# Similarity pairs of a graph layer taken in threes: norm products, pairs, and the items of the second product regrouped on TensorE

## The chip, the cores and the metric

One core of a Trainium2 chip runs the whole program. The metric is the device time of one execution in microseconds. The three timed executions of the kernel before took 2888.17, 2887.94 and 2880.52 us (median 2887.94). One further execution was profiled, and took 2876.98 us.

## The reference

N = 8192 nodes, D = 128. `h` is the layer-normed and rectified input. What matters here is the search for the four nearest rows of `z` and the second product:

```python
z = leaky_relu(lap_mul(A, h) @ W1 + b1, 0.1)
sq = sum(z * z, -1)
d2 = maximum(sq[:, None] + sq[None, :] - 2.0 * (z @ z.T), 0)
S = exp(-sqrt(d2 + 1e-10) / 2)
S = where(ranks < 4, S, 0)            # four largest of each row are kept
A2 = S + A
out = lap_mul(A2, h) @ W2 + b2        # lap_mul scales by 1/sqrt(row sum) on both sides
return x + out
```

## The kernel before, in words

The kernel has no planner: each engine's program is written out by hand, and semaphores order them. Four stretches follow each other: the first product with the adjacency matrix and its row sums, the second half of that product with `z` made from it, the search over `z @ z.T`, and the tail (the rest of the second product, the gathered neighbours, the output).

The change lies in the search. It runs over T = 64 tiles of 128 rows, and for each over NP = 8 pairs; a pair is 1024 columns, two halves of 512. `g = t * NP + p` counts the 512 pairs through. A pair lives in one of three PSUM buffers, `zz[g % 3]`, and takes these steps:

- TensorE writes minus half the squared norms of the columns into each half with a norm product (line 1157): two rows of the array are used, at row 0, 32, 64 or 96 according to `32 * (k % 4)`, where k is the half's number in the tile. It may begin once pair g - 3 was copied out of the buffer (`wait_zz`). Norms are issued four at a time, for two pairs, ahead of every even pair.
- Six products (lines 1162 to 1164: high by high, high by low, low by high, for each half) are added; the last one raises `zz_ready`.
- ScalarE copies the pair into the row buffer `v` (line 564, `copy_v`), which raises `v_copied`. `v` holds two tiles of rows, and the copy of a tile's first pair waits until VectorE has searched the tile two before (`top_found`).
- When all eight pairs of a tile were copied, VectorE finds the eight largest (MAX8, line 936) and their places (FIND_INDEX8, line 942).

Between the pairs stand the items of the second product, 384 in all. From pair 96 on (FIRST = 12 tiles) each pair has one item behind it, but for every 25th (16 pairs have none), so that the last item belongs to pair 495. An item is three products (lines 1138 to 1140), which raise `item_done`. What they read is prepared three items ahead (LEAD = 3): SP loads the 256 KB of an item into `ringS`, ScalarE makes its high part (`high`, line 571), and GpSimd makes its low part (`low`, line 717). High and low parts lie in rings of HL = 4 places, and ScalarE's program for a pair with item i is, in this order, the copy of the pair, whatever else stands at that pair, and the high part of item i + 3, with this wait ahead of it:

```python
if i >= HL:
    act.wait_ge(item_done, i - HL + 1)      # here i is the item that is prepared
act.activation(itH[:, i % HL], ringS[:, i % RS], ACT.Copy).then_inc(hi_ready, 1)
```

What else stands at certain pairs of ScalarE: `similar` (root, exponent, a table load; pair 2 of tiles 9, 17, ..., 57), `degree_root` (pair 6 of the same tiles), `scale_stage` (pairs 1 and 5 of tiles 10, 18, ..., 58) and `split_stage` (six pairs). GpSimd, at pair 4 of tiles 8, 16, ..., 56, waits until VectorE has searched all tiles before that one, and copies their places (line 727) ahead of the low part that follows. VectorE adds each finished group of eight items into `acc` (lines 970 and 973) ahead of a tile's search.

TensorE's order of four norms, pair, item, pair, item, stands in the last lines of the part that the change touches (the loop from line 1147); nothing in the other engines' programs is changed.

Of the kernel before, what the change touches and what calls it, by code (L numbers as in the profile page):

```python
# [12 lines left out]
P = 128  # L13
# [4 lines left out]
W = 512  # L18
# [21 lines left out]
def gnn_kernel(nc, x, at, W1, b1, W2, b2, out):  # L40
    C = at.shape[0]
    N = C * W
    T = N // P
# [5 lines left out]
    NP = N // ZP  # L49
# [8 lines left out]
    with ctx:  # L58
        def sb(name, shape, dt=F32, at_=ctx):
            return at_.enter_context(nc.sbuf_tensor(name, shape, dt))  # L60

        def sem(name):
            return ctx.enter_context(nc.semaphore(name))
# [3 lines left out]
        negones = sb("negones", [P, P], F32R)  # L67
# [50 lines left out]
        sqrow = sb("sqrow", [P, C // 4, W], F32R)  # L118
# [18 lines left out]
        zTH = sb("zTH", [P, N], F32R)  # L137
        zTL = sb("zTL", [P, N], F32R)
# [4 lines left out]
        zz = [ctx.enter_context(nc.psum_tensor(f"zz{i}", [P, ZP], F32)) for i in range(3)]  # L143
# [52 lines left out]
        zz_ready = sem("zz_ready")  # L196
        v_copied = sem("v_copied")
# [111 lines left out]
        def items_at(t, p):  # L309
            return [item_after[t * NP + p]] if t * NP + p in item_after else []  # L310
# [14 lines left out]
        for c in range(2 * SMALL // C):  # L325
            need = (c // 2) * (GI * C) + (c % 2) * JT
            g = pair_of[max(need - LEAD, 0)] - (4 if c == 0 else 2 if c == 1 else 0)
# [711 lines left out]
        def _(pe):  # L1039
# [13 lines left out]
            for ib in range(C):  # L1053
# [5 lines left out]
                for s in range(JT):  # L1059
                    for r in range(JT):  # L1060
                        last = pe.matmul(rs_bank[ib % 2][:, s:s + 1], sums[:, ib % 2, r * W + s * P:r * W + (s + 1) * P],
                                         one[:, 0:1], start=r == 0, stop=r == JT - 1)
# [66 lines left out]
            def multiply(i):  # L1129
                gi, u = divmod(i, GI)  # L1130
                b, ib = group_of(gi)
                if u == 0 and gi >= 2:
                    pe.wait_ge(acc_added, gi - 1)
                if ib == 0 and u % JT == 0:
                    pe.wait_ge(hsl_ready, 2 * b + u // JT + 1)
                pe.wait_ge(lo_ready, i + 1)
                dst = ab[gi % 2][:, :]
                pe.matmul(dst, hsH[:, u], itH[:, i % HL], start=u == 0, stop=False)
                pe.matmul(dst, hsH[:, u], itL[:, i % HL], start=False, stop=False)
                pe.matmul(dst, hsL[:, u], itH[:, i % HL], start=False, stop=u == GI - 1).then_inc(item_done, 1)  # L1140

            pe.wait_ge(zl_ready, C)
            def wait_zz(g):
                if g >= 3:
                    pe.wait_ge(v_copied, g - 2)

            pe.wait_ge(sqrow_in, 16 * 8)
            for t in range(T):
                mine = slice(t * P, (t + 1) * P)
                for p in range(NP):  # L1150
                    g = t * NP + p
                    if p % 2 == 0:
                        for k in range(2 * p, 2 * p + 4):
                            if k % 2 == 0:
                                wait_zz(t * NP + k // 2)
                            q = 32 * (k % 4)
                            pe.matmul(zz[(t * NP + k // 2) % 3][:, (k % 2) * W:(k % 2 + 1) * W], negones[q:q + 2, :],
                                      sqrow[q:q + 2, k // 4], start=True, stop=False)
                    for k in (2 * p, 2 * p + 1):
                        dst = zz[g % 3][:, (k % 2) * W:(k % 2 + 1) * W]  # L1160
                        cols = slice(k * W, (k + 1) * W)
                        pe.matmul(dst, zTH[:, mine], zTH[:, cols], start=False, stop=False)  # L1162
                        pe.matmul(dst, zTH[:, mine], zTL[:, cols], start=False, stop=False)  # L1163
                        last = pe.matmul(dst, zTL[:, mine], zTH[:, cols], start=False, stop=True)  # L1164
                    last.then_inc(zz_ready, 1)
                    for i in items_at(t, p):
                        multiply(i)

            def tail_tile(tn):
# [89 lines left out]
```

## Time and profile before

| what | before |
|---|---|
| timed executions, median (lowest to highest) | 2887.94 us (2880.52 to 2888.17) |
| profiled execution, its own time | 2876.98 us |
| its span | 2875.1 us |
| mean granted TensorE clock | 0.953 |
| TensorE busy | 2628.8 us (91%) |
| VectorE busy | 2486.4 us (86%) |
| ScalarE busy | 1534.4 us (53%) |
| GpSimd busy | 918.2 us (32%) |

The span runs from the first to the last instruction. The search goes from about 1146 us to about 2375 us of it. Busy shares are means over stretches with different limits; a matmul is recorded longer than it holds the engine, because successive ones overlap, so that the distance between starts is what counts. Times are microseconds from the span's start.

### The profile page before, as it was taken

The numbers are of one execution on the slowest core, as the hardware profiler recorded it, in microseconds if no ns is written. First come the engines' busy times: TensorE is split into PE (matmuls) and PEld (weight loads), VectorE is DVE, ScalarE is ACT, GpSimd is POOL, SyncE is SP. The second block draws the span as 40 slices with busy tenths as digits, with TensorE's granted clock in tenths as the row PEclk, the third lists the DMA queues.
The fourth block names the chain that finished last, engine by engine and source line by source line (L and its number), as shares of the span: only waits on it lengthen the run. The fifth ranks groups of instructions, "written<-read, shape, count | busy, mean of one in ns | idle before, by whom it ended". The sixth has DMA issues, their size and how long they took to land. (4 is left out here: it accounts for less than half of the span.)

```text
span 2875.1 us, 30313 instructions
## 1 busy us (share of the span) xinstructions
PE 2628.8 (91%) x10760; PEld 1831.3 (64%) x10760; DVE 2486.4 (86%) x1502; ACT 1534.4 (53%) x2292; POOL 918.2 (32%) x741
## 2 busy tenths in 40 slices
PE   1468899999899997988999999999999989999998
PEld 1234444544587775665777677777777756878877
DVE  7898989676488996899999999989999996878887
ACT  1211200000477775445676666666666746878876
POOL 0000000000000000001555555546555516888883
PEclk9677899999899998998999999999999999999999
DMA  9999999987599993001333333323332349999997
GB/s 402 421 422 412 422 421 407 361 312 286 202 358 354 350 350 134 19 0 37 109 120 109 111 116 111 117 96 131 104 122 103 119 140 370 394 388 392 392 384 288
DMA packets 151942, 710.71 MB, mean 247 GB/s; under 512 B 20400, under 2 KB 20784, under 8 KB 83184
## 3 DMA queue, kind: packets, MB, share of 16 engines
q1 hardware_dynamic: 137152, 671.22, 60.3%
q0 software_dynamic: 12944, 33.18, 3.4%
q10 hardware_dynamic: 1696, 4.39, 0.4%
q8 instruction: 85, 1.39, 0.2%
q14 instruction: 65, 0.53, 0.1%
HBM read 696.06 MB, written 12.65 MB: 246 GB/s over the span
## 5 line engine op out<-in xcount | busy, mean ns | idle before, releaser
L564 ACT ACTIVATE v<-zz 128x1024 f32<-128x1024 f32 x512 | 524.5, 1027 | 451.3 <-PE zz L1164 407.0
L717 POOL TENSOR_TENSOR itL<-ringS,itH 128x512 fp32r<-128x512 f32 x384 | 493.4, 1292 | 349.8 <-ACT itH L571 348.2
L936 DVE MAX8 top<-v 128x8 f32<-128x8192 f32 x64 | 555.8, 8684 | 25.8 <-ACT v L564 25.7
L942 DVE FIND_INDEX8 idx<-top,v 128x8 uint32<-128x8192 f32 x64 | 555.8, 8685 | 0.0
L995 DVE TENSOR_TENSOR tL<-ringT,tH 128x1024 fp32r<-128x1024 f32 x300 | 361.4, 1250 | 97.1 <-ACT tH L629 93.0
L1162 PE MATMUL zz<-zTH 128*128 128x512 f32 x1024 | 438.1, 428 | 0.0
L1164 PE MATMUL zz<-zTH,zTL 128*128 128x512 f32 x1024 | 408.3, 399 | 0.0
L1163 PE MATMUL zz<-zTL,zTH 128*128 128x512 f32 x1024 | 406.3, 397 | 0.0
L780 POOL DMA_INDIRECT nbr<-hs_dram,I x256 | 340.8, 1331 | 88.4 <-issue 82.2
L629 ACT ACTIVATE tH<-ringT 128x1024 fp32r<-128x1024 f32 x300 | 306.5, 1054 | 72.9 <-DMA ringT<-adj_in 36.3
L868 DVE TENSOR_TENSOR sL<-v,sH 128x1024 fp32r<-128x1024 f32 x240 | 285.8, 1222 | 47.8 <-ACT sH L512 43.5
L512 ACT ACTIVATE sH<-v 128x1024 fp32r<-128x1024 f32 x240 | 250.5, 1058 | 79.3 <-PE ab L1084 70.0
L841 DVE TENSOR_TENSOR sums<-sums,ring 128x2048 f32<-128x2048 f32 x104 | 243.3, 2340 | 28.5 <-DMA ring<-adj_in 22.4
L841 DVE TENSOR_TENSOR sums<-sums,v 128x2048 f32<-128x2048 f32 x104 | 244.8, 2354 | 22.9 <-DMA v<-adj_in 16.8
L1048 PE MATMUL ab<-ring,v 128*128 128x512 f32 x496 | 239.5, 639 | 27.4 <-DMA ring<-adj_in 27.4
L1162 PEld LDWEIGHTS zz<-zTH 128*128 128x128 f32 x1024 | 196.6, 192 | 97.0 <-issue 65.2
L571 ACT ACTIVATE itH<-ringS 128x512 fp32r<-128x512 f32 x384 | 239.0, 623 | 0.3 <-DMA ringS<-adj_in 0.3
L1048 PE MATMUL ab<-v 128*128 128x512 f32 x464 | 219.4, 628 | 15.3 <-DMA v<-adj_in 12.0
L1164 PEld LDWEIGHTS zz<-zTH,zTL 128*128 128x128 f32 x1024 | 197.0, 192 | 46.1
L1163 PEld LDWEIGHTS zz<-zTL,zTH 128*128 128x128 f32 x1024 | 197.7, 193 | 32.7
L462 ACT ACTIVATE dinv<-rr 128x4 f32<-128x4 f32 x16 | 3.3, 206 | 396.4 <-DVE rr L824 396.4
L1048 PEld LDWEIGHTS ab<-ring,v 128*128 128x128 f32 x496 | 100.9, 206 | 157.2 <-issue 124.8
(135 smaller groups left out, 3969.6 us busy)
## 6 DMA issues: line engine op xcount, KB each, us to landing
v<-adj_in SPq DMA_DIRECT2D x240, 1024.0 KB, 7.4
ringT<-adj_in SPq DMA_DIRECT2D x160, 1024.0 KB, 7.7
ring<-adj_in SPq DMA_DIRECT2D x120, 1024.0 KB, 15.1
ringS<-adj_in SPq DMA_DIRECT2D x384, 256.0 KB, 3.0
own_tile<-adj_in SPq DMA_DIRECT2D x16, 1024.0 KB, 12.2
v<-x_in ACTq DMA_DIRECT2D x8, 512.0 KB, 8.4
h_dram<-v POOLq DMA_DIRECT2D x8, 512.0 KB, 8.4
xr<-x_in SPq DMA_DIRECT2D x16, 256.0 KB, 6.7
```

The costliest lines, as they stand in the source:

```text
L564: act.activation(v[:, (t % 2) * N + p * ZP:(t % 2) * N + (p + 1) * ZP], zz[(t * NP + p) % 3][:, :], ACT.Copy).then_inc(v_copied, 1)
L629: act.activation(tH[:, hn % 4], ringT[:, tn % RT, h * HW:(h + 1) * HW], ACT.Copy).then_inc(th_ready, 1)
L717: pool.tensor_tensor(itL[:, i % HL], ringS[:, i % RS], itH[:, i % HL].bitcast(F32), ALU.subtract).then_inc(lo_ready, 1)
L780: pool.indirect_dma_start(nbr[:, t % NE, k], None, hs_dram, bass.IndirectOffsetOnAxis(ap=I4[:, t, k:k + 1], axis=0)).then_inc(nbr_loaded[t ...
L841: dve.tensor_tensor(total, total, tile1(n), ALU.add).then_inc(summed, 1)
L936: dve.max(top8[:, t % BLK], v[:, (t % 2) * N:(t % 2 + 1) * N]).then_inc(maxed, 1)
L942: dve.max_index(idx8[:, t % BLK], top8[:, t % BLK], v[:, (t % 2) * N:(t % 2 + 1) * N]).then_inc(top_found, 1)
L995: dve.tensor_tensor(tL[:, hn % 4], ringT[:, tn % RT, h * HW:(h + 1) * HW], tH[:, hn % 4].bitcast(F32), ALU.subtract).then_inc(tl_ready, 1)
L1048: last = pe.matmul(ab[ib % 2][:, :], h_all[:, jg * JT + r], a[:, r * W:(r + 1) * W], start=jg == 0 and r == 0, stop=jg == ib and r == JT - 1)
L1162: pe.matmul(dst, zTH[:, mine], zTH[:, cols], start=False, stop=False)
L1163: pe.matmul(dst, zTH[:, mine], zTL[:, cols], start=False, stop=False)
L1164: last = pe.matmul(dst, zTL[:, mine], zTH[:, cols], start=False, stop=True)
```

## The change

TensorE's loop over tiles and pairs becomes a loop over three pairs at a time, through tile boundaries. For each three it issues the six norm products, then the three pairs, then the items that belong to them. `similar_to` and `norms` hold the same instructions as before, and the waits on `v_copied` are the same ones, placed ahead of a pair's two norms.

```diff
+            def norms(g0, pairs):
+                for g in range(g0, g0 + pairs):
+                    if g >= 3:
+                        pe.wait_ge(v_copied, g - 2)
+                    for k in (2 * (g % NP), 2 * (g % NP) + 1):
+                        q = 32 * (k % 4)
+                        pe.matmul(zz[g % 3][:, (k % 2) * W:(k % 2 + 1) * W], negones[q:q + 2, :],
+                                  sqrow[q:q + 2, k // 4], start=True, stop=False)
+            def similar_to(g):
+                t, p = divmod(g, NP)
+                mine = slice(t * P, (t + 1) * P)
+                for k in (2 * p, 2 * p + 1):
+                    dst = zz[g % 3][:, (k % 2) * W:(k % 2 + 1) * W]
+                    cols = slice(k * W, (k + 1) * W)
+                    pe.matmul(dst, zTH[:, mine], zTH[:, cols], start=False, stop=False)
+                    pe.matmul(dst, zTH[:, mine], zTL[:, cols], start=False, stop=False)
+                    last = pe.matmul(dst, zTL[:, mine], zTH[:, cols], start=False, stop=True)
+                last.then_inc(zz_ready, 1)
...
-            for t in range(T):
-                mine = slice(t * P, (t + 1) * P)
-                for p in range(NP):
-                    g = t * NP + p
-                    if p % 2 == 0:
-                        for k in range(2 * p, 2 * p + 4):
-                            if k % 2 == 0:
-                                wait_zz(t * NP + k // 2)
-                            q = 32 * (k % 4)
-                            pe.matmul(zz[(t * NP + k // 2) % 3][:, (k % 2) * W:(k % 2 + 1) * W], negones[q:q + 2, :],
-                                      sqrow[q:q + 2, k // 4], start=True, stop=False)
-                    for k in (2 * p, 2 * p + 1):
...
-                    for i in items_at(t, p):
+            for g0 in range(0, T * NP, 3):
+                here = range(g0, min(g0 + 3, T * NP))
+                norms(g0, len(here))
+                for g in here:
+                    similar_to(g)
+                for g in here:
+                    for i in items_at(g // NP, g % NP):
                         multiply(i)
```

## Rows read from the trace of the kernel before

**Rows 1.** The page's 40 slices of the span: busy tenths of TensorE, its granted clock.

```profile
PE   1468899999899997988999999999999989999998
PEclk9677899999899998998999999999999999999999
```

**Rows 2.** Timeline of VectorE, searches and adds: start, us, engine, line, operation, [idle before].

```profile
1396.54 0.69 DVE L970 COPY acc<-ab 128x512 f32<-128x512 f32 x1 [0.90 <-ACT v L564]
...
1415.52 0.69 DVE L970 COPY acc<-ab 128x512 f32<-128x512 f32 x1 [0.89 <-ACT v L564]
...
2322.34 8.69 DVE L936 MAX8 top<-v 128x8 f32<-128x8192 f32 x1
...
2339.74 8.68 DVE L936 MAX8 top<-v 128x8 f32<-128x8192 f32 x1
```

**Rows 3.** Timeline of TensorE, two pairs with their items, four norms ahead.

```profile
1404.54 0.39 PE L1164 MATMUL zz<-zTH,zTL 128*128 128x512 f32 x1
...
1405.22 0.39 PE L1140 MATMUL ab<-itH,hsL 128*128 128x512 f32 x1
1405.54 0.51 PE L1157 MATMUL zz<-sqrow,negones 2*128 2x512 f32 x4
1405.98 0.50 PE L1162 MATMUL zz<-zTH 128*128 128x512 f32 x1
1406.32 0.39 PE L1163 MATMUL zz<-zTL,zTH 128*128 128x512 f32 x1
...
1407.24 0.40 PE L1164 MATMUL zz<-zTH,zTL 128*128 128x512 f32 x1
...
1410.73 0.50 PE L1162 MATMUL zz<-zTH 128*128 128x512 f32 x1
```

**Rows 4.** Timeline of the weight loads (PEld) in the same stretch.

```profile
1406.32 0.19 PEld L1164 LDWEIGHTS zz<-zTH,zTL 128*128 128x128 f32 x1
...
1410.72 0.19 PEld L1162 LDWEIGHTS zz<-zTH 128*128 128x128 f32 x1 [0.25 <-issue]
```

**Rows 5.** Timeline of ScalarE in the same stretch: a copy and a high part.

```profile
1404.97 1.03 ACT L564 ACTIVATE v<-zz 128x1024 f32<-128x1024 f32 x1 [0.50 <-PE zz L1164]
...
1405.89 0.62 ACT L571 ACTIVATE itH<-ringS 128x512 fp32r<-128x512 f32 x1
```

**Rows 6.** Timeline of a stretch without items: a tile's first copies, TensorE behind them.

```profile
1214.63 1.94 ACT L564 ACTIVATE v<-zz 128x1024 f32<-128x1024 f32 x2 [5.03 <-DVE idx L942]
...
1215.70 0.79 PE L1157 MATMUL zz<-sqrow,negones 2*128 2x512 f32 x2 [3.36 <-ACT v L564]
...
1217.02 0.63 PE L1163 MATMUL zz<-zTL,zTH 128*128 128x512 f32 x1
...
1217.45 0.63 PE L1164 MATMUL zz<-zTH,zTL 128*128 128x512 f32 x1
...
1221.80 0.51 PE L1157 MATMUL zz<-sqrow,negones 2*128 2x512 f32 x4
```

**Rows 7.** Timeline of ScalarE where other work stands between copies.

```profile
2234.44 0.22 ACT L592 ACTIVATE dist<-dist 128x32 f32<-128x32 f32 x1
...
2236.11 0.61 ACT L571 ACTIVATE itH<-ringS 128x512 fp32r<-128x512 f32 x1
2236.63 1.01 ACT L564 ACTIVATE v<-zz 128x1024 f32<-128x1024 f32 x1
...
2250.72 1.27 ACT L579 ACTIVATE stage<-stage,dinv 128x128 f32<-128x128 f32 x4
```

**Rows 8.** Waits from 1370 to 2300 us: us in total, times, longest.

```profile
PEld ab L1138 <- POOL itL L717: 18.8, 14, 2.8
```

**Rows 9.** Timelines of TensorE at two such waits (the first item's too), then GpSimd.

```profile
1358.29 0.76 PE L1138 MATMUL ab<-itH,hsH 128*128 128x512 f32 x1 [7.11 <-POOL itL L717]
...
2224.17 0.50 PE L1138 MATMUL ab<-itH,hsH 128*128 128x512 f32 x1 [1.75 <-POOL itL L717]
...
2222.85 5.00 POOL L717 TENSOR_TENSOR itL<-ringS,itH 128x512 fp32r<-128x512 f32 x4
```

More of the change, by code:

```diff
@@ L1142, in _ @@
             pe.wait_ge(zl_ready, C)
-            def wait_zz(g):
-                if g >= 3:
-                    pe.wait_ge(v_copied, g - 2)
             pe.wait_ge(sqrow_in, 16 * 8)
-            for t in range(T):
-                mine = slice(t * P, (t + 1) * P)
-                for p in range(NP):
-                    g = t * NP + p
-                    if p % 2 == 0:
-                        for k in range(2 * p, 2 * p + 4):
-                            if k % 2 == 0:
-                                wait_zz(t * NP + k // 2)
-                            q = 32 * (k % 4)
-                            pe.matmul(zz[(t * NP + k // 2) % 3][:, (k % 2) * W:(k % 2 + 1) * W], negones[q:q + 2, :],
-                                      sqrow[q:q + 2, k // 4], start=True, stop=False)
-                    for k in (2 * p, 2 * p + 1):
[L1160 to L1165, printed above, removed]
-                    for i in items_at(t, p):
```

## The prediction

> **What bounds the kernel now.** I read the page's slices first: TensorE is at nine tenths or more nearly throughout the second half of the span, and its granted clock dips in the slices where the search begins [rows 1]. So the search has two stretches. The timeline of VectorE tells which engine sets the pace in each. A tile's two searches take 17.40 us when nothing is added (2322.34 to 2339.74) and with the add of 0.69 us some 18.0; where tiles carry items they follow each other every 18.98 us, with 0.9 us of idle ahead of each, put down to the last copy [rows 2]. So with items (pairs 96 to 495) TensorE sets the pace, and VectorE could give back at most 1.0 us a tile. Without items (12 tiles at the start, two at the end) VectorE does: ScalarE waited 5.03 us for its search before a tile's first copy, and TensorE stood 3.36 us behind that [rows 6].
>
> The timeline of TensorE gives the pace itself. Two pairs with two items and four norms go from 1405.98 to 1410.73: 4.75 us, so 7.12 for three. Within it a product starts every 0.228 us (three from 1404.54 to 1405.22 make 0.68), so 18 products are 4.10 and the four norms cost 0.65: the first starts 0.32 after the last product, the pair 0.44 later, and the pair's second product 0.34 after its first [rows 3].
>
> **The change part by part.** *Norms.* 1024 norms stay, but in 170 groups of six and one of four in place of 256 of four. In before all four of a group use different rows of the array and are shown with one start. In after the fifth and sixth use the rows of the first two. No row shows that, so I bound it: at least one product's step, 0.23 (the weights are loaded ahead, as the load of line 1164 starts with the product before it still running [rows 3, 4]), at most a whole round, 0.44, as from norms to pair, where the load stood idle for 0.25 and started with its product [rows 3, 4]. Three pairs then take 18 × 0.228 + 9 × 0.228 + 0.65 + 0.23 = 7.03 us, or 7.24. The first would be worth -0.09 a group, the second costs +0.12.
>
> The Trainium skill ("TensorE: Matmul & The Clock Gate", the mechanism in Part 3) has a rule against the change: a weight load overlaps products in flight only where it goes to other rows of the array. The full-size products contradict it here, since their loads overlap on the same rows [rows 3, 4]; it may hold for norms. By it the group takes 7.24.
>
> *Items behind the third pair.* This is the new wait. ScalarE's program is unchanged: copy of pair 1, high(i+3), copy of pair 2, high(i+4), copy of pair 3, high(i+5). With four places, high(i+4) waits for item i to be done. In before item i stood right behind its pair; now it stands behind all three. Queued behind high(i+4) is the copy of pair 3, and for that copy TensorE's fifth norm waits, and behind the norm the next group. I follow it from the start of a group's first product:
> - last product of pair 1 at 1.26 (1405.98 to 1407.24 [rows 3]), of pair 2 at 2.63, of pair 3 at 4.00, each 6 × 0.228 on; of item i at 4.68, of i+2 at 6.05.
> - A copy starts 0.43 after its last product (1404.54 to 1404.97) and the high part 0.92 after the copy [rows 3, 5]; a copy that is ready follows a high part after 0.52 (2236.11 to 2236.63 [rows 7]). So ScalarE reaches high(i+4) at about 3.97, and waits there until 4.68 + 0.43 = 5.11. The copy of pair 3 starts at 5.63.
> - A waiting norm starts 1.07 to 1.08 after the copy's start (1214.63 to 1215.70 [rows 6]): the fifth norm at 6.70. The first four start at 6.05 + 0.32 = 6.37 without waiting.
> - The next group starts 0.44 after the fifth norm: 7.14.
>
> So even where the second round of norms is hidden, ScalarE's chain ends last and the group takes 7.14; where it isn't, 7.24. I take the middle, 7.19: +0.07 over 7.12. Of 134 groups with items 16 have one item fewer and some six stand at a block's end, treated below; 110 × 0.07 = **+7.7 us** (both ends: +2 and +13). GpSimd's low parts (1.25 us each in a row [rows 9]) and SP's loads hang on the high parts, but three low parts are 3.75 of 7.14 us, and each is due a group later: nothing.
>
> *ScalarE's other work.* In before a pair's copy had about 1.6 us to spare (norms need only the pair two before). Now it has none: the slack ahead of high(i+4) is 5.11 - 4.04 = 1.06 for work at the first or second pair of a group, and 2.8 at the third. `similar` takes 2236.11 - 2234.44 = 1.67, `degree_root` about 1.5 (the same with one function fewer), `scale_stage` 1.17 to 1.27 [rows 7]. Counting pairs modulo three, of the six, six and twelve with items 4, 4 and 8 hit: 4 × 0.6 + 4 × 0.45 + 8 × 0.1 = 5.0; somewhat less where the norms end last: **+4.6** (0 if there is spare time I don't see, 8 if all hit).
>
> *Pairs without an item.* Where the first or second of a group lacks it, no wait arises. Where the third does (5 times), the chain still ends at 7.14 where before took 7.12 - 0.68 = 6.44: 5 × 0.7 = 3.5; taken as **+3.0** (0 to 3.5).
>
> *The ends of blocks.* Six times GpSimd waits for a search to end, and TensorE then waits for low parts: 18.8 us in all [rows 8], with a fall of the clock behind some. At one such wait the item was due 1.75 us after TensorE was free, and four low parts followed at 1.25 [rows 9]. Grouping puts up to two more pairs (2.7 us) ahead of that item: twice none (the item is its group's third), twice one pair, twice two. But three items then follow at 1.25 instead of 0.68. I work out 1.7 saved with two pairs and 0.75 with one, together 5, and 3 more where the clock no longer falls: **-8** (-15 to 0). The first item's wait of 7.11 [rows 9] shrinks in the same way: **-2** (-3 to 0).
>
> *Tiles without items.* The fifth norm now waits for the pair just finished: 4.00 + 0.43 + 1.07 + 0.44 = 5.94 us for three pairs [rows 3, 5, 6], 15.8 a tile, still under 17.40. In the first tile, which VectorE waits for, two such waits of 1.2 come in, less one group of norms and plus the wider ones: **+2.1**. From then on VectorE covers it. The cover is thinnest in tiles 4, 7 and 10, whose first pair is the last of a group: only one pair is ready when ScalarE is released, and the last copy ends at 1.07 + 0.44 + 2 × 5.94 + 1.26 + 0.43 + 1.03 = 16.1 at the full clock. After the stop of 3.36 us products came every 0.43 us (1217.02 to 1217.45), the lower of the clock's two levels (1.2 and 2.4 GHz), until about 1221.8 [rows 6]. That stop becomes about 4.4 us ahead of these three tiles; some 5 us at the lower level cost 2.5: 18.6 against 17.40, so 3 × 1.2 = **+3.6** (0 to 10). The last two tiles are covered.
>
> The tail begins from the last searches and moves with them, one for one.
>
> **Sum.** 7.7 + 4.6 + 3.0 - 8 - 2 + 2.1 + 3.6 = +11.0 us. The profiled execution took 2876.98 us (span 2875.1 and 1.9 around it), so 2888. It lies 11 us under the median of 2887.94, from which I forecast: 2899.
>
> **Rivals.**
> - *No change.* The chain ends at 7.14 (+2), the clock holds (0) and the blocks' ends give back 8 to 15: 2 + 5 + 3.5 - 8 - 2 + 2.1 = +2.6, or -4 at the most: about 2889. For it: ScalarE's chain comes out within 0.1 us of TensorE's, and so may hide whichever way the norms go. Against: it needs all small terms to fall well.
> - *Faster.* The second round of norms is hidden and ScalarE is in time after all, if an item's end reaches it some 0.1 us sooner than a pair's did: 7.03, -0.09 × 110 = -10, and then nothing for pairs without an item: -10 + 4 - 8 - 2 + 2.1 + 3.6 = -10: 2878. It decides from a chain under 7.0. For it: TensorE does set the pace, and 85 groups of norms fewer are fewer changes. Against: three measured steps in a row have to be too long.
> - *Norms serial by the rule above.* 7.24, +13, sum +16: 2904. I count it within the forecast, as about two fifths of its chance.
> - *The clock stays low where there are no items.* With three pairs at 0.43 a product, 7.7, and 0.73 + 1.5 us around them, a group takes 10 and a tile 27 us against 17.40: +100 over eleven tiles: 2990. For it: a stop at each group. Against: in before the full level came back while TensorE worked on after its stop (the norms of 1221.80 take 0.51, those of 1215.70 took 0.79 [rows 6]), and the new stops are a third as long.
>
> **How the numbers follow.** What a measurement of this kernel can tell is about 0.3%, 8.7 us. Forecast 0.47, its own range 2890 to 2915; no change 0.36; faster 0.13; clock 0.04. The forecast's edge lies within 8.7 us and the no-change case's edge beyond it, about as often: slower 0.49, same 0.38, faster 0.13. Range 2877 to 2918: from the faster case to the upper ends of the forecast's terms; the clock case is left out.
>
> **What would show it.** In the timeline of after, with items: groups 7.14 to 7.24 apart; ScalarE idle about 1.1 us ahead of the second high part of each group, released by item i (line 1140); the fifth norm waiting on the copy, 1.07 after its start. If the fifth norm starts with the first four and does not wait, the chain is wrong; if groups are 7.03 apart, the faster rival holds. VectorE's idle ahead of the add should stay at 0.9 or grow; waits for `itL` after 1370 us should fall from 18.8 to about 10. The forecast is wrong if VectorE's idle shrinks towards zero, or if tiles 4, 7 and 10 show VectorE waiting by more than some 2 us.

## The result, and the profile after

The changed kernel took 2899.39 us (median of six runs, 2894.05 to 2903.64) against 2884.09 us for the kernel before in the same session (six runs, 2880.52 to 2888.17): a ratio of 1.0051, 95% interval 1.0035 to 1.0067. It is slower, by 15.3 us at the medians. Its profiled execution took 2898.89 us.

The page of the changed kernel, its first line and two of the 40 slices' rows, answers [rows 1]:

```profile
span 2897.0 us, 30313 instructions
...
PE   1468899999899997888999999999999989999998
...
PEclk9778899999999998999999999999999999999999
```

TensorE is busy for 2627.4 us where it was 2628.8, and its mean granted clock is 0.958 where it was 0.953, so the longer span is neither that of more work on TensorE nor of a lower clock. One group of three on TensorE, with the items of the group ahead of it (line 1140 is an item's last product, 1149 the norms, 1158 a pair's first product), answers [rows 3]; below it ScalarE in the same stretch, which answers [rows 5]:

```profile
1403.08 0.39 PE L1140 MATMUL ab<-itH,hsL 128*128 128x512 f32 x1
...
1404.76 0.91 PE L1149 MATMUL zz<-sqrow,negones 2*128 2x512 f32 x6
1405.59 0.50 PE L1158 MATMUL zz<-zTH 128*128 128x512 f32 x1
...
1412.77 0.50 PE L1158 MATMUL zz<-zTH 128*128 128x512 f32 x1
```

```profile
1400.10 1.03 ACT L564 ACTIVATE v<-zz 128x1024 f32<-128x1024 f32 x1 [1.65 <-PE zz L1160]
1401.02 0.63 ACT L571 ACTIVATE itH<-ringS 128x512 fp32r<-128x512 f32 x1
1401.54 1.02 ACT L564 ACTIVATE v<-zz 128x1024 f32<-128x1024 f32 x1
1403.56 0.63 ACT L571 ACTIVATE itH<-ringS 128x512 fp32r<-128x512 f32 x1 [1.00 <-PE ab L1140]
1404.10 1.01 ACT L564 ACTIVATE v<-zz 128x1024 f32<-128x1024 f32 x1
```

A group takes 1412.77 - 1405.59 = 7.18 us; three pairs took 7.12. ScalarE stands idle for 1.00 us ahead of the second high part, released by the item's last product; the third copy follows it at once, and the row of the norms, 0.91 long, has a gap in it. The weight loads show the gap (start, duration, what the load waited for):

```profile
1404.75 0.19 PEld L1149 LDWEIGHTS zz<-sqrow,negones 2*128 2x128 f32 x4 [0.35 <-issue]
1405.16 0.18 PEld L1149 LDWEIGHTS zz<-sqrow,negones 2*128 2x128 f32 x2 [0.22 <-ACT v L564]
```

Four loads, then 0.22 us of waiting for the third copy, then the last two, 1.06 us after that copy's start. Over the whole stretch with items (waits from 1370 to 2300 us: us in total, times, longest) the same wait stands in a row of its own, beside ScalarE's and the one that answers [rows 8]:

```profile
ACT itH L571 <- PE ab L1140: 99.0, 100, 1.2
...
PEld zz L1149 <- ACT v L564: 38.7, 122, 1.4
...
PEld ab L1138 <- POOL itL L717: 13.6, 12, 2.7
```

Where a group has no wait, the six norms show their own price. At 1850 us a pair before had no item, and ScalarE was in time:

```profile
1850.52 0.39 PE L1140 MATMUL ab<-itH,hsL 128*128 128x512 f32 x1
1850.84 0.73 PE L1149 MATMUL zz<-sqrow,negones 2*128 2x512 f32 x6
1851.50 0.50 PE L1158 MATMUL zz<-zTH 128*128 128x512 f32 x1
```

```profile
1850.83 0.29 PEld L1149 LDWEIGHTS zz<-sqrow,negones 2*128 2x128 f32 x6 [0.35 <-ACT v L564]
```

From the norms to the pair it takes 0.66, against 0.44 for four [rows 3]: 0.22 for two norms more, one product's step and not a round of 0.44. All six loads are done within 0.29 us, so the fifth and sixth run beside the first two norms, which start at 1850.84, are recorded as some 0.50 us long and use the same rows.

Where the time went along the span is read from the starts of VectorE's searches, of which a tile has one. Four of the 64:

```profile
1164.12 8.70 DVE L936 MAX8 top<-v 128x8 f32<-128x8192 f32 x1 [27.40 <-ACT v L564]
...
1288.00 8.70 DVE L936 MAX8 top<-v 128x8 f32<-128x8192 f32 x1 [1.37 <-ACT v L564]
...
1344.15 8.70 DVE L936 MAX8 top<-v 128x8 f32<-128x8192 f32 x1 [2.39 <-ACT v L564]
...
2371.91 8.68 DVE L936 MAX8 top<-v 128x8 f32<-128x8192 f32 x1
```

and of the kernel before the first and the last of these:

```profile
1162.32 8.70 DVE L936 MAX8 top<-v 128x8 f32<-128x8192 f32 x1 [25.48 <-ACT v L564]
...
2357.13 8.68 DVE L936 MAX8 top<-v 128x8 f32<-128x8192 f32 x1
```

The last search begins 14.78 us later. That is what the search costs, and about the difference of the medians; the profiled run's span is 21.9 us longer because its tail, which the change doesn't touch, took 7.1 us more. Tails differ from run to run: in the profiles of this study they took 2.0 to 15.8 us more than in the profile of before, without any order by kernel. So the table below, from one profiled execution of each kernel, stops at the last search.

In the table each column is the time from one search's start to the next, summed over a kind of tile: us for before, differences for the others. "8n + 1" ends at the search of tiles 17, 25, ..., 57; GpSimd's copy of the places, `similar` and `degree_root` stand in it. "8n + 2" holds the two `scale_stage`, "8n + 3" what follows the second; "other" are 24 tiles without any of these. The last two tiles are the same throughout. The last column is how much later the last search begins.

| kernel | to first search | tiles 1-11 | 12, 13 | 8n | 8n+1 | 8n+2 | 8n+3 | other | last search |
|---|---|---|---|---|---|---|---|---|---|
| before, us | 1162.3 | 192.8 | 42.0 | 113.0 | 140.9 | 108.2 | 112.7 | 450.3 | |
| changed | 1.8 | 4.6 | 0.6 | -1.3 | -4.8 | 4.4 | 4.1 | 5.3 | 14.8 |
| threes with items only | -3.0 | 0.0 | 0.8 | -1.3 | -5.0 | 4.5 | 3.9 | 5.5 | 5.3 |
| copies first | 5.0 | 4.8 | 2.3 | -0.6 | -5.2 | 12.9 | 12.1 | -2.4 | 29.0 |
| item behind its pair | 1.5 | 4.7 | 1.3 | 3.4 | -4.4 | 9.8 | 7.2 | 12.9 | 36.4 |
| high parts two ahead | 3.6 | 4.7 | 2.4 | 13.0 | 2.4 | 18.3 | 13.0 | 1.0 | 58.3 |
| store and load late | 3.0 | 4.6 | 0.8 | -1.3 | -3.4 | 9.1 | 1.6 | 5.5 | 19.8 |
| extra copies early | 2.3 | 4.7 | 0.7 | -1.3 | -2.0 | 7.5 | 2.1 | 5.6 | 19.8 |
| extra copies late | 3.0 | 4.7 | 3.9 | 3.8 | -5.4 | 9.2 | 7.9 | 23.2 | 50.4 |
| before, extra copies | 2.4 | 0.0 | 0.0 | 0.0 | -4.8 | 0.4 | 0.9 | 0.0 | -1.1 |
| before, places late | 1.9 | 0.0 | 0.0 | 0.1 | -19.3 | 0.4 | 0.0 | 0.0 | -16.9 |
| before, GpSimd late | -0.7 | 0.0 | -0.1 | 0.2 | -19.2 | 0.2 | -3.8 | -0.8 | -24.2 |
| threes, GpSimd late | 0.3 | 0.0 | 0.8 | 0.9 | -16.1 | 8.9 | 1.8 | 5.4 | 2.0 |
| copies first, GpSimd late | 0.4 | 0.0 | 2.0 | 2.7 | -16.0 | 11.6 | 5.1 | -1.5 | 4.4 |

One tile stands out in the changed kernel. In the one from 1498.26 to 1520.16 us (8n + 3) it lost 3.5 us alone. GpSimd, and TensorE behind it:

```profile
1498.99 0.55 POOL L708 DMA_DIRECT2D stage<-h_dram  x1 [3.63 <-DMA hs_dram<-stage]
1499.55 5.00 POOL L717 TENSOR_TENSOR itL<-ringS,itH 128x512 fp32r<-128x512 f32 x4
```

```profile
1500.89 0.50 PE L1138 MATMUL ab<-itH,hsH 128*128 128x512 f32 x1 [1.69 <-POOL itL L717]
```

After the block's second scaling GpSimd stores the stage, waits 3.63 us for the store to land, loads the next, and only then makes four low parts in a row. TensorE waits 1.69 us for the first of them, its weight load 2.12. In the kernel before four low parts follow this store too (from 1491.88), but GpSimd waited 2.33 us there and the load 0.53.

### The profile page after: what moved, and what is told of

Its sections match the earlier page's. It is cut to its first block and busy times, and to the rows that moved or that the text cites. A ratio compares the mean times of both kernels' runs of the same rounds, so it can differ in the third digit from the quotient of the medians.

```text
span 2897.0 us, 30313 instructions
## 1 busy us (share of the span) xinstructions
PE 2627.4 (91%) x10760; PEld 1844.8 (64%) x10760; DVE 2491.3 (86%) x1502; ACT 1521.4 (53%) x2292; POOL 919.8 (32%) x741
## 3 DMA queue, kind: packets, MB, share of 16 engines
q10 hardware_dynamic: 1696, 4.39, 0.4%
q8 instruction: 85, 1.39, 0.2%
## 5 line engine op out<-in xcount | busy, mean ns | idle before, releaser
L1158 PE MATMUL zz<-zTH 128*128 128x512 f32 x1024 | 425.2, 415 | 0.0
L1149 PE MATMUL zz<-sqrow,negones 2*128 2x512 f32 x1024 | 160.6, 494 | 53.6 <-ACT v L564 45.3
```

## The experiments

The theory tested is the prediction's: a group is set by the chain from an item's last product over ScalarE's high part and third copy to the fifth norm; the norms by themselves are cheaper in threes. The rivals are that TensorE's norms set it, or ScalarE's total work. Each ratio is to runs of the kernel before beside it, with medians of 2883.72 to 2885.98 us.

**Copies first.** ScalarE copies all three pairs of a group and then makes the three high parts, so no copy stands behind a wait for an item.

```diff
-            for t in range(T):
-                for p in range(NP):
+            for g0 in range(0, T * NP, 3):
+                here = range(g0, min(g0 + 3, T * NP))
+                for g in here:
+                    t, p = divmod(g, NP)
                     copy_v(t, p)
...
-                    for i in items_at(t, p):
+                for g in here:
+                    for i in items_at(g // NP, g % NP):
```

> After, with ScalarE copying all three pairs of a group before it makes the three high parts; TensorE's order is that of after. Theory (ScalarE's chain: item i, second high part, third copy, fifth norm): the third copy no longer stands behind the wait for item i, groups with items fall from 7.18 us to 7.03, the fifth norm waits for nothing there, ScalarE's other work has 1.1 us to spare: 14.8 us lost in the search of after, minus 110 x 0.15 = 16.5, minus 5 to 8 for other work and pairs without items: ratio to before about 0.997. First rival (the width of six norms itself costs the time): groups stay at 7.18, ratio 1.005. Second rival (the loss is in the tiles without items and at the ends of blocks, groups hardly count): the group falls but VectorE becomes the bound at 18.0 a tile, ratio 1.002 to 1.004.

Measured: 2913.48 us, ratio 1.0093 (1.0068 to 1.0118). The total missed, while the group did what the chain says. The pair's first products are 1437.89 - 1430.88 = 7.01 apart (steady groups here take 7.01 or 7.03), the 7.03 of the prediction's cheaper case; and soon after, TensorE stands behind VectorE (timelines of TensorE and ScalarE):

```profile
1430.88 0.50 PE L1160 MATMUL zz<-zTH 128*128 128x512 f32 x1
...
1437.89 0.50 PE L1160 MATMUL zz<-zTH 128*128 128x512 f32 x1
...
1445.83 0.50 PE L1151 MATMUL zz<-sqrow,negones 2*128 2x512 f32 x2 [1.07 <-ACT v L564]
```

```profile
1444.76 1.02 ACT L564 ACTIVATE v<-zz 128x1024 f32<-128x1024 f32 x1 [2.76 <-DVE idx L944]
```

The 24 other tiles gave only 2.4 us. They are uneven: some hold two ends of a group and some three, and the shorter ones take 17.99 us, which is VectorE's own pace (two searches and an add [rows 2]), so part of a gain meets VectorE at once. In 8n + 2 and 8n + 3 it lost 25 us, 16.5 more than the changed kernel: high parts come in threes and late there, and the waits of TensorE's weight loads for low parts, 13.6 us in the changed kernel, are 23.3 in this one. The clock falls with such stops. One of them:

```profile
1655.33 0.77 PE L1140 MATMUL ab<-itH,hsH 128*128 128x512 f32 x1 [3.40 <-POOL itL L719]
```

From 1654.8 to 1661.6 the granted clock is 0.50. In these two columns it is so for 40.8 us, in the changed kernel for none. A product starts every 0.43 us at the lower level and every 0.228 at the full one, so this could cost up to 19 us (an estimate): a large part of the loss is likely the clock's, behind stops, and not the group's.

**Item behind its pair.** Norms six at a time as in the change, but each item right behind its pair, so that the high parts never wait.

```diff
                 for g in here:
                     similar_to(g)
-                for g in here:
                     for i in items_at(g // NP, g % NP):
```

> After, with each item right behind its own pair again; six norms stay in one group ahead of three pairs. Theory (what releases the third buffer sets the group): no high part waits for an item now, but the third pair ends two items later, at 4.00 + 1.37 = 5.37 us of the group; its copy starts at 5.80, the fifth norm at 6.87 and the next group at 7.29: slower than after by 0.11 x 110 = 12 us, less some 5 for other work: ratio to before 1.007. Rival (the regrouped items cost the time): the group goes to 7.03 to 7.12 and the ratio to 1.000.

Measured: 2926.52 us, ratio 1.0146 (1.0120 to 1.0172). Timeline of TensorE's norms, and the waits from 1370 to 2320 us:

```profile
1407.63 1.01 PE L1149 MATMUL zz<-sqrow,negones 2*128 2x512 f32 x6
1414.92 1.01 PE L1149 MATMUL zz<-sqrow,negones 2*128 2x512 f32 x6
```

```profile
PEld zz L1149 <- ACT v L564: 52.4, 125, 2.0
```

Groups are 7.29 apart. Here only one item, not three, lies between the third pair and the norms that need its copy: 0.68 us of cover in place of 2.05. So taking the items behind the three pairs is the better half of the change, and six norms ahead need that cover. The total was expected at 1.007 and missed: of the 36.4 us in the table 12.9 are the other tiles, 4.7 tiles 1 to 11, and 16.0 the columns from 8n to 8n + 3, which no run takes apart.

**High parts two ahead.** LEAD is 2 in place of 3, so that ScalarE prepares item i + 2 at item i and its second high part waits for an item long finished.

```diff
-LEAD = 3
+LEAD = 2
```

> After, with items prepared two ahead (LEAD = 2) instead of three: the second high part of a group then waits for item i - 1, which is done, and only the high part behind the third copy waits for item i. Theory (the wait for item i ahead of the third copy is the cost): groups fall to 7.03, as with the copies first; at the six ends of blocks one low part fewer is ready when GpSimd stands still, 1 to 2.4 us each: ratio to before 0.998 to 1.002. Rival (order of copies and high parts as such, not this wait): groups stay at 7.18 and the ends of blocks add 6 to 14 us, ratio 1.007 to 1.010.

Measured: 2943.71 us, ratio 1.0206 (1.0179 to 1.0232). Timeline of TensorE, one group, and a wait from 1370 to 2320 us:

```profile
1429.41 0.50 PE L1158 MATMUL zz<-zTH 128*128 128x512 f32 x1
...
1435.76 0.74 PE L1149 MATMUL zz<-sqrow,negones 2*128 2x512 f32 x6
1436.42 0.50 PE L1158 MATMUL zz<-zTH 128*128 128x512 f32 x1
```

```profile
PEld ab L1138 <- POOL itL L717: 42.8, 29, 5.6
```

The total missed by far, and the group did again what the chain says: 7.01, with the norms at 0.66. A second way of taking the wait away gives the same group, so the 0.17 us above it are the chain's. With one item less in stock, TensorE waits 42.8 us for low parts in place of 13.6, and the four columns from 8n to 8n + 3 lose 46.7 us. The granted clock is at 0.50 for 68 us of tiles 14 to 61, 41 of them in 8n, where the changed kernel has 10 in all.

**Threes with items only.** The pairs without items go as before, in twos; threes from pair 96 to 497.

```diff
+            for g0 in range(0, FROM, 2):
+                as_before(g0)              # two pairs' norms, pair, item, pair, item
-            for g0 in range(0, T * NP, 3):
+            for g0 in range(FROM, TO, 3):  # FROM = 96, TO = 498
...
+            for g0 in range(TO, T * NP, 2):
+                as_before(g0)
```

> After's order only from pair 96 to pair 497; the pairs before and behind in the order of before (four norms, pair, pair). Theory: the first search starts 1.8 us sooner than in after and tiles 4, 7 and 10 make VectorE wait for nothing, together 6.4 us back; the rest of after's loss (8.4 us of 14.8 in the search) stays: ratio to before 1.003. Rival (the tiles without items are covered, the loss is all in groups with items): ratio 1.005.

Measured: 2895.26 us, ratio 1.0039 (1.0021 to 1.0056). In the table tiles 1 to 11 cost nothing and the rest of the search stays as in the changed kernel: the 4.6 us of the tiles without items belong to the threes there. The first column, 1.8 and -3.0, differs by more than the first tile's price; it holds all that comes ahead of the search as well, and there the kernels with unchanged first tiles spread from -3.0 to 2.4.

**Extra copies early, extra copies late, and the same in the kernel before.** Two ScalarE copies of 128x80 that nobody reads, in each of the 134 groups: once behind the second pair's copy, where ScalarE waits anyway; once behind that wait, ahead of the third copy; and at this second place in the kernel before.

```diff
+            spare = sb("spare", [P, 4, 80])
...
+                    if FIRST * NP <= g < 498 and g % 3 == 1:   # late, and before: == 2, ahead of copy_v
+                        for s in range(2):
+                            act.activation(spare[:, g // 3 % 2 * 2 + s], zTH[:, 0:80], ACT.Copy)
```

> The changed kernel, and in each group of three (134 groups from the thirteenth tile on) two more ScalarE copies of 128x80, about 0.6 us together, that nobody reads, behind the second pair's copy. Theory (the group's chain runs from an item's last product over ScalarE's high part and third copy to the next norms; ahead of that product ScalarE has about 1 us to spare): they fit into the wait, groups stay at 7.18 us, ratio to the kernel before 1.003 to 1.009 as the changed kernel. Rival (ScalarE's total work sets the group): 0.6 us x 134 = 80 us more, ratio about 1.03.

> The same two copies, behind the waiting high part and ahead of the third copy of each group. Theory: this place is on the chain, so each group takes 0.5 to 0.6 us more, 7.7 us; 134 groups give 65 to 80 us, ratio about 1.03. Rival (the group is set by TensorE's own work, the copies only end near it): no more than 20 us, ratio under 1.012.

> The kernel before, with the same two copies ahead of every third copy of a pair, at the place where the one above has them. Theory: there the high part waits for no product that the copy then holds up, ScalarE is idle for about 0.8 us ahead of each copy, and the time stays: ratio 0.997 to 1.004. Rival (ScalarE is as near to the bound before as after): 0.6 us x 134 = 80 us, ratio about 1.03.

Measured: early 2908.02 us, ratio 1.0080 (1.0058 to 1.0103); late 2939.22 us, ratio 1.0183 (1.0158 to 1.0208); in the kernel before 2885.85 us, ratio 1.0007 (0.9993 to 1.0020). ScalarE's timelines, of the early kernel:

```profile
1410.31 0.43 ACT L607 ACTIVATE spare<-zTH 128x80 f32<-128x80 f32 x2
1411.42 0.63 ACT L572 ACTIVATE itH<-ringS 128x512 fp32r<-128x512 f32 x1 [0.68 <-PE ab L1144]
```

of the late one, with TensorE's two rounds of norms:

```profile
1408.16 0.63 ACT L572 ACTIVATE itH<-ringS 128x512 fp32r<-128x512 f32 x1 [1.00 <-PE ab L1144]
1408.70 0.41 ACT L606 ACTIVATE spare<-zTH 128x80 f32<-128x80 f32 x2
1409.02 1.01 ACT L565 ACTIVATE v<-zz 128x1024 f32<-128x1024 f32 x1
```

```profile
1410.08 0.50 PE L1153 MATMUL zz<-sqrow,negones 2*128 2x512 f32 x2 [0.21 <-ACT v L565]
1410.51 0.50 PE L1162 MATMUL zz<-zTH 128*128 128x512 f32 x1
...
1418.00 0.50 PE L1162 MATMUL zz<-zTH 128*128 128x512 f32 x1
```

and of the kernel before with them:

```profile
1408.73 0.42 ACT L606 ACTIVATE spare<-zTH 128x80 f32<-128x80 f32 x2
1409.99 1.03 ACT L565 ACTIVATE v<-zz 128x1024 f32<-128x1024 f32 x1 [0.84 <-PE zz L1168]
```

These three settle it for the steady group. The copies hold ScalarE for 0.32 us (1408.70 to 1409.02; I had reckoned with 0.6). Early, they come out of the wait, 0.68 in place of 1.00, a steady group still takes 7.18, and the other tiles take what they take in the changed kernel (5.6 against 5.3); the 4.0 us more in the columns 8n + 1 to 8n + 3 lie in tiles with ScalarE's other work, which may already fill that wait; that isn't shown. Late, the group grows from 7.18 to 1418.00 - 1410.51 = 7.49, by these 0.32 but for the last digit (0.31 times 134 groups are 42 us, or 0.0144 on top of 1.0051), and the norms show the whole chain: copy 1409.02, fifth norm 1.06 later, pair 0.43 after that. In the kernel before they vanish in 0.84 us of idle that is still left. It is the place that costs, not the amount; the change turned a place with over a microsecond to spare into one with none.

**Store and load late.** GpSimd's store behind the low part of its pair, the next load one pair later.

```diff
-                    if post_at(t, p) is not None:
-                        ...                      # wait, store, load the next stage
                     for i in items_at(t, p):
                         ...
+                    if post_at(t, p) is not None:
+                        ...                      # wait and store
+                    if g and post_at((g - 1) // NP, (g - 1) % NP) is not None and order < len(stage_order):
+                        load_stage(order)
```

> After, with one edit in GpSimd's program: at pairs 1 and 5 of tiles 10, 18, ..., 58 the store of the scaled rows stands behind the pair's low part instead of ahead of it, and the next load one pair later. Theory: in tiles 18, 19, 26, 27, ..., 58, 59 after lost 8.5 us in the search because GpSimd stands still for ScalarE's scaling and for the store ahead of low parts that groups now want three at once; with the edit these tiles lose 0 to 3 us: ratio to before 1.002 to 1.003. Rival (ScalarE's scaling itself delays the third copy, as the prediction had it): they keep most of the 8.5, ratio 1.005.

Measured: 2906.43 us, ratio 1.0082 (1.0062 to 1.0102). Missed. Column 8n + 3 gained 2.5 us, as the stop of 1.69 is gone, but 8n + 2 lost 4.7 more: the load now lands later, and what waits for it is ScalarE's second scaling, with a copy behind it (timelines of ScalarE and TensorE):

```profile
1808.26 1.28 ACT L579 ACTIVATE stage<-stage,dinv 128x128 f32<-128x128 f32 x4 [2.02 <-DMA stage<-h_dram]
```

```profile
1811.02 0.50 PE L1149 MATMUL zz<-sqrow,negones 2*128 2x512 f32 x2 [2.08 <-ACT v L564]
```

A delay of 2.02 us on ScalarE comes out as 2.08 on TensorE, where a steady group waits 0.22: nearly all of it arrives, as with the copies above.

**Before, places late; before, GpSimd late.** The stops at the blocks' ends, which both kernels have, are GpSimd's: it waits for a search ahead of the low parts. The first kernel moves that copy of the places, the second the store and load above too, both in the kernel before.

```diff
-                    if t % BLK == 0 and t and p == 4:
-                        b = t // BLK - 1
-                        pool.wait_ge(top_found, t)
-                        pool.tensor_copy(I4[:, b * BLK:(b + 1) * BLK], idx8[:, :, 0:TOP]).then_inc(idx_kept, 1)
...
                     for i in items_at(t, p):
                         ...                      # the pair's low part
+                    if t % BLK == 1 and t > 1 and p == 0:
+                        b = t // BLK - 1
+                        pool.wait_ge(top_found, t - 1)
+                        pool.tensor_copy(I4[:, b * BLK:(b + 1) * BLK], idx8[:, :, 0:TOP]).then_inc(idx_kept, 1)
```

> The kernel before with only the one of GpSimd's two moves: its copy of a block's indices (which waits for VectorE's last index search) stands behind the low part of a later pair. If the stops of TensorE at the ends of the seven blocks are this wait, the six tiles at the ends of blocks lose about 19 us together as with both moves, and the ratio is near 0.993; if the late store and load beside the second scaling gave it, the ratio is 1.000.

> Before, with that edit and one more: GpSimd copies a block's places at pair 0 of the next tile, behind its low part, instead of at pair 4 ahead of it, so that it no longer waits for a search ahead of low parts. Theory: the 18.8 us of TensorE's waits for low parts and the falls of the clock behind them were GpSimd's stops; 10 to 20 us go, until VectorE's 18.0 a tile is the bound: ratio to before 0.993 to 0.997. Rival (VectorE sets the time through the ends of blocks anyway): 0.998 to 1.000.

Measured: the places alone 2870.02 us, ratio 0.9947 (0.9927 to 0.9968); both 2859.43 us, ratio 0.9925 (0.9906 to 0.9945), which is faster than either of the two kernels. GpSimd at one of these copies, in the kernel with the places alone:

```profile
1609.55 0.21 POOL L751 COPY I<-idx 128x32 uint32<-128x32 uint32 x1
1610.29 1.29 POOL L717 TENSOR_TENSOR itL<-ringS,itH 128x512 fp32r<-128x512 f32 x1 [0.54 <-ACT itH L571]
```

It doesn't wait for the search any more; the low part behind it waits for its high part alone. Six tiles give back 19.3 us, as with both moves; store and load add 3.8 in 8n + 3. Not all of the 19.3 is the stops' own length: behind three of them the kernel before ran at a granted clock of 0.50, for 13.6 us together, and in both of these kernels tiles 14 to 61 have no such stretch. At 0.43 us a product for 0.228 that is up to 6.4 us (an estimate). The waits of TensorE for low parts from 1370 to 2300 us fall from 18.8 [rows 8] to this, with both moves:

```profile
PEld ab L1138 <- POOL itL L717: 0.3, 1, 0.3
```

**Threes and copies first, with GpSimd late.** Threes from pair 96 to 497 and both of GpSimd's moves; the second kernel with the copies first too.

> Threes only from pair 96 to 497, ScalarE's program as in before, and both of GpSimd's moves. Theory: groups at 7.18 against 7.12, that is 0.06 x 110 = 7 us more than before with the same moves: ratio to before 0.996 to 0.999. Rival (without GpSimd's stops the groups of three hide more than pairs do): equal to before with the moves or better.

> Threes only from pair 96 to 497, ScalarE's copies first, and both of GpSimd's moves. Theory: groups at 7.01 us, VectorE's 18.0 a tile nearly the bound, no stops of GpSimd, tiles without items as in before: 2 to 3 us better than before with the same moves: ratio to before 0.992 to 0.996. Rival (TensorE runs into VectorE's pace, stops, and its clock falls, as where the copies came first alone): 0.998 to 1.004.

Measured: 2886.57 us, ratio 1.0009 (0.9997 to 1.0022), and 2888.58 us, ratio 1.0014 (1.0003 to 1.0025). Against the kernel before with the same two moves the threes cost 2.0 + 24.2 = 26.2 us of search, though the tiles without items go in twos here. The stops of GpSimd had hidden a part of the price: where no stop is left to be shortened, 8n + 1 is 3.1 us worse than without threes, 8n + 2 and 8n + 3 together 14.3. Up to 6.4 us of this can be the clock's (an estimate): it is at 0.50 for 13.7 us of these columns, in the kernel before with the moves for none. In the first of the two no wait of TensorE for a low part is left from 1370 to 2300 us; but ScalarE waits 6.3 us, in five waits, for the later load of the stage, and one of them (1.99 us) comes out on TensorE as 2.05. With both moves in the kernel before ScalarE waits for that load as much, 5.9 us in five waits, and it costs nothing there (8n + 2: 0.2). With the copies first as well, ScalarE waits 21.2 us for that load, TensorE's loads again 12.1 us for low parts, and the clock is at 0.50 for 31 us of tiles 14 to 61. Both forecasts missed; the second lies in the range of its rival, whose stops and lower clock the trace shows.

## Why the prediction came out, and where its steps missed

The forecast was +11.0 us on 2888, 2899 in all; measured were +15.3 at the medians and +14.8 at the last search. That 2899 lies so near to 2899.39 is luck: the run of before that it started from, 2887.94, lay 4 us over the median of the six, and the sum of the terms was 4 us short.

- *The chain.* Its links came in the order worked out, each within 0.05 us. From a group's first product (1398.41, 7.18 ahead of 1405.59) the item's last product starts at 4.67 (worked out: 4.68), the waiting high part at 5.15 (5.11), the third copy at 5.69 (5.63), the next group at 7.18 (7.14). The links that were short are from the item's end to the high part, 0.48 and not the 0.43 of a copy, and from there to the copy, 0.54 for 0.52. The value taken for the group, 7.19, is right by these links and not by the reason given for it, a middle between 7.14 and 7.24.
- *The norms.* The upper bound of a round of 0.44 is wrong: two norms more cost 0.22. The Trainium skill ("TensorE: Matmul & The Clock Gate", the mechanism in Part 3) lets a weight load overlap products in flight only on other rows of the array. Here the fifth and sixth load go to the rows of the first two and run beside them, six loads in 0.29 us; the trace does not agree. The rival built on that rule, 7.24 and 2904, falls with it.
- *Steady groups.* Predicted +7.7 over 110 groups at 0.07; at the measured 0.06 (7.18 against 7.12) they are 6.6. The 24 other tiles hold 64 groups, eight of which lack an item: by the prices of pairs without one, below, 56 × 0.06 + 2 × 0.74 - 6 × 0.11 = 4.2 us; they took 5.3.
- *Tiles without items.* The first tile: +1.8 for +2.1, as far as a column that spreads by 5 us over kernels with the same work there can tell. Tiles 4, 7 and 10: +4.6 for +3.6, with VectorE waiting 0.57, 1.37 and 2.39 us, growing from one to the next; the last is over the 2 us named as a sign against the forecast. The stops ahead of these tiles are as worked out (4.39, 4.37 and 4.30 us for 4.4). What grows is the time at the lower level behind them: the granted clock is 0.50 for 3.99, 5.75 and 5.89 us, against "some 5". In tile 10 `scale_stage` also stands ahead of a copy, which the prediction left out, and the norms that need this copy wait 1.39 us where the other groups there wait 0.68. The mechanism was right and the size 1 us short. The row of these norms:

```profile
1340.09 0.50 PE L1149 MATMUL zz<-sqrow,negones 2*128 2x512 f32 x2 [1.39 <-ACT v L564]
```

- *The ends of blocks.* Predicted -8, measured -4.8, or -5.8 without the 1.0 us that steady groups add to these six tiles (16 groups at 0.06). The prediction read all 18.8 us of waits for low parts as the ends': only 13.8 lie there, and some 5 beside GpSimd's stores. In the changed kernel it is 8.7 and 4.9, together 13.6, not about 10. How much of the -4.8 is the grouping's isn't settled, as the clock takes part. The kernel before with extra copies shows -4.8 there too, nearly all from two of its six ends: the loads wait 2.85 and 2.17 us at both as in the kernel before, but the granted clock behind them is 1.00, where it was 0.50 (1914.6 to 1921.4 and 2225.2 to 2228.6). In the changed kernel it is 0.50 behind three ends, for 10.2 us in place of 13.6. Two ends were worse in it, by 2.5 and 1.0 us. At the first item the wait of 7.11 became three of 0.53, 0.22 and 0.27; its tile ended 1.2 us sooner and the next took 1.9 more, so that the -2 can't be read by itself.
- *GpSimd "nothing".* This step failed. Its low parts were costed in a steady row, where three take 3.75 of 7.14 us, and its stores weren't. Beside one that it waits 3.63 us for, TensorE's load waited 2.12 us where before it waited 0.53. That tile lost 3.5 us; with the store moved behind the low part it lost 1.4, so some 2 were the stop's.
- *Pairs without an item.* Predicted +3.0. Where the third pair lacks it, undisturbed groups take 7.17 or 7.18 us, against 6.44 worked out for before, as predicted. Where the first or second does, eight take 6.32 to 6.34, 0.11 less than before, which the prediction put at nothing. With five and some ten of them it is 5 × 0.74 - 10 × 0.11 = +2.6.
- *ScalarE's other work.* Predicted +4.6. The columns 8n + 2 and 8n + 3 cost 8.5, of which some 2 are that stop and 1.9 the steady groups (32 at 0.06): 4.6 are left, where the two scalings had been given 8 × 0.1. What `similar` and `degree_root` cost is hidden in 8n + 1, behind what the ends of blocks gave back; without stops that column costs the 3.1 above, at most 2.1 of it theirs, for 4.2. No run takes these apart; by this reading the whole is at most 6.7, and the scalings were put too low.
- *The rival "faster"* had its chain wrong and its point right: groups of 7.01 do come as soon as the wait is gone, in two ways. But both ways lost more elsewhere than the groups gave. *The clock staying low* did not come: behind the stops of tiles 4, 7 and 10 it was back at 1.00 within 6 us.

## What to carry to other kernels

Grouping more of one engine's work saves its changes of operation (here 0.1 us in 7.1) and makes another engine's program, in its written order, the chain that ends last: before regrouping, follow each waiting instruction of the other engine and see what is queued behind it and how much idle stands ahead of it. A test of that is cheap: put a useless instruction on either side of the wait; what is free on one side and costs one for one on the other lies on the chain. And look at the one-off stops first: two of GpSimd's waits, moved behind the work that others needed, gave 24 us of search, up to 6 of them by the clock, where the regrouping had some 13 to win in its groups (7.12 - 7.02 = 0.10 us, times 134).

## What the runs showed of the hardware

- Six norm products in a row cost 0.66 us up to the next full product where four cost 0.44, although the last two use the rows of the first two; their six weight loads took 0.29 us together.
- What ScalarE waits for from TensorE reaches it a little sooner or later by what it is: a copy starts 0.43 us after the start of a pair's last product, a high part 0.48 after an item's.
- A TensorE norm that waits for a ScalarE copy starts 1.06 to 1.07 us after the start of the copy, in the changed kernel, in those with extra copies and in that with copies first.
- The clock does not follow from a stop's length alone: behind loads that waited 2.85 and 2.17 us it was granted at 0.50 in the kernel before, and at 1.00 in that kernel with extra copies.
